# Three gathered and two dense positions per body, four layout banks, and weighted one-hot rows made by ScalarE

### Which function is being tuned?

```
qh = (x @ Wq.T + bq).reshape(-1, H, 2, HALF)
sub_scores = einsum('nhcf,hcef->nhce', qh, keys)        # 128 keys per half
s, idx = top_k(sub_scores, 8)
all_scores = s[:, :, 0, :, None] + s[:, :, 1, None, :]
all_idx = idx[:, :, 0, :, None] * 128 + idx[:, :, 1, None, :]
best_s, best_pos = top_k(all_scores, 8)
indices = take_along_axis(all_idx, best_pos)
x = einsum('nd,nhkd->nhk', q_tok, w_down[indices])
vals = gelu(x) * softmax(best_s)
out = einsum('nhk,nhkd->nd', vals, w_up[indices])
```

### Which lines change?

Bodies have three gathered and two dense positions, so that 28 bodies and two last gathered positions make up the 142; a dense position spreads over 12 steps. Gathered positions go from 96 to 86, dense ones from 46 to 56. The lay-out writes four PSUM banks in turn; the fourth is one of the two that hold the key scores, so TensorE waits for `picked` ahead of it and for the values to be weighed behind it. The second one-hot rows are no longer compared by DVE and scaled by ScalarE: ScalarE makes |e - e2| and from it relu(w - w |e - e2|). The h that is normalised next is loaded into a buffer of its own (`next_h`).

```diff
-GATHERED, DENSE = 4, 2
+GATHERED, DENSE = 3, 2
-PREP_AT, SPLIT_AT = 5, 6
-PLACE_1, PLACE_2 = (2, 3, 5, 6), (3, 5, 6, 8)
-DENSE_PREPARED = {1: (4, 5, 1), 3: (7, 10, 2)}
-DENSE_LOADED = {0: (2, 5), 2: (5, 10)}
+PREP_AT, DENSE_PREP_AT, SPLIT_AT = 5, 1, 6
+PLACE_1, PLACE_2 = (2, 4, 5), (4, 5, 7)
+DENSE_PREPARED = {0: (3, 4, 1), 2: (6, 8, 2)}
+DENSE_LOADED = {1: (4, 8), 2: (7, 9)}
...
-DOWN_AT = {0: 2, 1: 2, 2: 2, 3: 2, 4: 2, 5: 2, 6: 2, 7: 2}
-UP_AT = {8: 2, 9: 2, 10: 2, 11: 2, 12: 2, 13: 2, 14: 2, 15: 2}
-LAY_AT = [15] * ITEMS
-FIRST_HOT_AT = 13
-WEIGHTS_TAKEN = {0: 0, 2 * HEADS: 1}
+DOWN_AT = {0: 3, 1: 3, 2: 3, 3: 3, 4: 2, 5: 2}
+UP_AT = {6: 3, 7: 3, 8: 3, 9: 3, 10: 2, 11: 2}
+LAY_AT = [11] * ITEMS
+FIRST_HOT_AT = 9
+WEIGHTS_TAKEN = {0: 0, HEADS: 1}
...
-        if self.prepared_dense() is not None and head < INDEX:
+        if self.prepared_dense() is not None and DENSE_PREP_AT <= head < DENSE_PREP_AT + INDEX:
...
+        next_h = take(D)
-        pair_weight = take(P // 2)
+        pair_weight, minus_weight, minus_e2 = (take(P // 2) for _ in range(3))
-        G_BANKS = 3
+        lay_ps = work_ps + [m.ps[:, 3, :].rearrange("p (n k) -> p n k", k=P)]
+        G_BANKS = len(lay_ps)
...
+                if head == 7 and w.next_prepares():
+                    for q, phase, is_dense, *_ in w.preparations(5):
+                        if phase == NORM and not is_dense:
+                            act.wait_ge(xn_made, q + 1)
+                    act.dma_start(next_h, hmid[:, w.target(3)[0], :]).then_inc(next_in, 16)
...
-            def scale_hot(w, c):
-                act.wait_ge(hot_made, w.d * ITEMS + (c + 1))
+            def weighted_hot(w, c):
+                if c == 0:
+                    act.wait_ge(coef_made, w.d + 1)
+                if c >= HOT_BUFS:
+                    act.wait_ge(g_made, w.d * (2 * ITEMS) + 2 * (c - HOT_BUFS + 1))
+                hot = [hot2[c % HOT_BUFS][:, i * EXP:(i + 1) * EXP] for i in range(HOT)]
                 for i in range(HOT):
                     t = c * HOT + i
-                    hot = hot2[c % HOT_BUFS][:, i * EXP:(i + 1) * EXP]
-                    last = nc.scalar.activation(hot, hot, ACT.Copy, scale=pair_weight[:, t:t + 1])
+                    last = nc.scalar.activation(hot[i], m.count[:, :], ACT.Abs, bias=minus_e2[:, t:t + 1])
+                last.then_inc(distances, 1)
+                act.wait_ge(distances, w.d * ITEMS + (c + 1))
+                for i in range(HOT):
+                    t = c * HOT + i
+                    last = nc.scalar.activation(hot[i], hot[i], ACT.Relu, bias=pair_weight[:, t:t + 1],
+                                                scale=minus_weight[:, t:t + 1])
                 last.then_inc(hot_scaled, 1)
...
-            def lay_out(w, c):
+            def lay_out(w, c, q):
+                pe.wait_ge(hot_made, w.d * ITEMS + (c + 1))
                 pe.wait_ge(hot_scaled, w.d * ITEMS + (c + 1))
...
-                if c == G_BANKS // 2:
+                if c == 1:
                     pe.wait_ge(dense_read, w.d + 1)
+                    pe.wait_ge(picked, q * 2 + 3)
...
-                        last = pe.matmul(work_ps[(2 * c + side) % G_BANKS][:, i, :],
+                        last = pe.matmul(lay_ps[(2 * c + side) % G_BANKS][:, i, :],
...
+                    if items_at(w, 2 * at - 1):
+                        pe.wait_ge(v_done, w.d * (2 * ITEMS) + (2 * ITEMS + V_CREDIT))
...
             def make_hot(w, c):
-                for hot, row in ((hot1, 0), (hot2, 1)):
-                    last = dve.tensor_tensor(blocks_of(hot[c_buf], HOT), bcast_mid(m.count[:, :], HOT),
-                                             bcast_last(split_ps[:, row, c * HOT:(c + 1) * HOT], EXP), ALU.is_equal)
-                last.then_inc(hot_made, 1)
+                dve.tensor_tensor(blocks_of(hot1[c % HOT_BUFS], HOT), bcast_mid(m.count[:, :], HOT),
+                                  bcast_last(split_ps[:, 0, c * HOT:(c + 1) * HOT], EXP),
+                                  ALU.is_equal).then_inc(hot_made, 1)
...
-                                dve.wait_ge(h_in[b], r * 16 + 16)
-                            normalise(dense_h if is_dense else h_buf[b], pos, b)
+                                dve.wait_ge(next_in, w.tile * 16 + 16)
+                            normalise(dense_h if is_dense else next_h, pos, b)
```

More of the change, by code:

```diff
@@ L769, in enter, with next_prepares @@
         self.d = self.r * DENSE + self.side
+    def next_prepares(self):
+        buf, tail = (self.buf + 1, not self.dense) if self.buf + 1 < GATHERED else (0, self.last)
+        if tail:
+            return buf + 2 < TAIL_POS
+        return not self.last or buf + 2 < GATHERED + TAIL_POS
     def prepared_dense(self):
@@ L799, in preparations @@
             found.append((self.r * ROUND_POS + place, phase, False) + self.target(ahead))
-        if self.prepared_dense() is not None and head < INDEX:
+        if self.prepared_dense() is not None and DENSE_PREP_AT <= head < DENSE_PREP_AT + INDEX:
             q, pos, _ = self.prepared_dense()
-            found.append((q, head, True, pos, GATHERED, None))
+            found.append((q, head - DENSE_PREP_AT, True, pos, GATHERED, None))
         return found
@@ L841, in build_experts @@
         rows_in = [ctx.enter_context(nc.semaphore(f"g_rows_in{h}")) for h in range(HEADS)]
-        (split_step, split_made, split_turned, coef_made, hot_made, hot_scaled, g_made, v_done, s_made,
+        (split_step, split_made, split_turned, coef_made, hot_made, distances, hot_scaled, g_made, v_done, s_made,
          s_taken, up_used, dense_read) = new_semaphores(
-            nc, ctx, "d", "split_step split_made split_turned coef_made hot_made hot_scaled g_made v_done s_made "
+            nc, ctx, "d", "split_step split_made split_turned coef_made hot_made distances hot_scaled g_made v_done s_made "
             "s_taken up_used dense_read")
@@ L850, in build_experts @@
         h_stored = [ctx.enter_context(nc.semaphore(f"h_stored{b}")) for b in range(GATHERED)]
-        dense_in, dense_res_in, dense_stored = new_semaphores(nc, ctx, "h", "dense_in dense_res_in dense_stored")
+        dense_in, dense_res_in, dense_stored, next_in = new_semaphores(
+            nc, ctx, "h", "dense_in dense_res_in dense_stored next_in")
         n_rows, n_v, n_ring = HEADS * TOPK * ROW, EXP * P, CHUNK_RING * CHUNK_BLOCKS * P
@@ L1054, in run @@
                     for c in hot_ahead(w, 2 * at):
-                        scale_hot(w, c)
+                        weighted_hot(w, c)
                     tanh(w, head)
@@ L1070, in _ @@
                 load(b, b)
+            act.dma_start(next_h, hmid[:, 2, :]).then_inc(next_in, 16)
             act.dma_start(dense_h, hmid[:, GATHERED, :]).then_inc(dense_in, 16)
@@ L1073, in _ @@
                 copy_turned(q, to)
+                if q == 1:
+                    act.dma_start(dense_h, hmid[:, GATHERED + 1, :]).then_inc(dense_in, 16)
                 bias_queries(q, 0)
@@ L1192, in run @@
                             dense_down(w, c)
-                        for c in items_at(w, 2 * at):
-                            lay_out(w, c)
                     if earlier(w, head, 2):
@@ L1200, in run @@
                         for c in items_at(w, 2 * at + 1):
-                            lay_out(w, c)
+                            scored_last = [q for q, phase, *_ in preparations if phase == PAIRS_PHASE]
+                            lay_out(w, c, scored_last[0])
                         for c in share(UP_AT, at):
@@ L1316, in take_weights @@
                 dve.wait_ge(split_turned, d + 1)
-                dve.tensor_copy(pair_weight, split_ps[:, 2, :]).then_inc(coef_made, 1)
+                dve.tensor_copy(pair_weight, split_ps[:, 2, :])
+                dve.tensor_scalar(minus_weight, split_ps[:, 2, :], -1.0, None, ALU.mult)
+                dve.tensor_scalar(minus_e2, split_ps[:, 1, :], -1.0, None, ALU.mult).then_inc(coef_made, 1)
             def make_hot(w, c):
-                if c == 0:
-                    dve.wait_ge(coef_made, w.d + 1)
-                c_buf = c % HOT_BUFS
-                for hot, row in ((hot1, 0), (hot2, 1)):
-                    last = dve.tensor_tensor(blocks_of(hot[c_buf], HOT), bcast_mid(m.count[:, :], HOT),
-                                             bcast_last(split_ps[:, row, c * HOT:(c + 1) * HOT], EXP), ALU.is_equal)
-                last.then_inc(hot_made, 1)
+                dve.tensor_tensor(blocks_of(hot1[c % HOT_BUFS], HOT), bcast_mid(m.count[:, :], HOT),
+                                  bcast_last(split_ps[:, 0, c * HOT:(c + 1) * HOT], EXP),
+                                  ALU.is_equal).then_inc(hot_made, 1)
             def weigh_values(w, c):
@@ L1337, in weigh_values @@
                     values = v[:, :, t:t + HOT]
-                    dve.tensor_tensor(values, values, work_ps[n % G_BANKS][:, 0:HOT, :].rearrange("p t b -> p b t"),
```

(10 more changed lines are left out.)

### Where does the old version spend its time?

The page is one execution under the profiler, slowest core; times in us unless marked ns, Lnnn a source line. Parts: engine busy times, 40 slices in busy tenths (PEclk is TensorE's granted clock), DMA queues, the critical chain, the costliest instruction groups (busy, mean ns, idle before and its releaser), DMA issues.

```text
span 8647.9 us, 195572 instructions
## 1 busy us (share of the span) xinstructions
PE 7037.7 (81%) x58801; PEld 6581.2 (76%) x58801; DVE 6317.6 (73%) x32713; ACT 4442.4 (51%) x13578; POOL 6046.6 (70%) x6332
## 2 busy tenths in 40 slices
PE   8876888887888888888888888888888878888864
PEld 8645887887887787788778778778778878877863
DVE  1487777877877877777777777777778778778762
ACT  0243565555555555555555555555655655555542
POOL 0345777777777777777777777777777777777777
PEclk9997887887888888788788888888878878888875
DMA  7424675666666666667667667666656666666753
GB/s 268 181 80 140 219 227 183 216 219 195 203 220 205 196 213 218 187 215 221 188 211 221 197 199 222 207 192 217 219 184 220 219 192 210 219 199 199 226 156 100
DMA packets 597443, 1730.08 MB, mean 200 GB/s; under 512 B 131924, under 2 KB 175576, under 8 KB 596312
## 3 DMA queue, kind: packets, MB, share of 16 engines
q0 software_dynamic: 294912, 805.70, 31.0%
q1 hardware_dynamic: 249408, 877.38, 30.7%
q10 hardware_dynamic: 51992, 33.71, 1.3%
HBM read 1679.04 MB, written 18.61 MB: 196 GB/s over the span
## 4 chain that ended last, share of the span: by engine, by line
PE 60%; DVE 15%; ACT 8%; issue 7%; POOL 3%; ACTq 0%; DVEq 0%; DMA 0%; POOLq 0%
PE ps L1148 17%; PE ps L1172 13%; PE ps L1133 13%; PE ps L1162 11%; DVE big L1338 5%; PE ps L1114 4%; POOL big L949 3%; PE ps L1104 3%; ACT scratch L1039 2%; ACT big L1014 2%; DVE scratch L1243 2%; ACT scratch L966 2%; ACT scratch L1022 2%; DVE big L1359 1%; DVE scratch L1238 1%
## 5 line engine op out<-in xcount | busy, mean ns | idle before, releaser
L949 POOL DMA_INDIRECT big<-in_table,scratch x6144 | 5855.3, 953 | 2107.7 <-issue 1925.8
L1148 PE MATMUL ps<-scratch 64*128 64x128 f32 x11776 | 1460.2, 420 | 671.7 <-DVE big L1338 564.7
L1148 PEld LDWEIGHTS ps<-scratch 64*128 64x128 f32 x11776 | 1271.0, 311 | 856.3 <-issue 767.2
L1039 ACT ACTIVATE scratch<-ident,scratch 128x128 f32<-128x128 f32 x6144 | 1874.0, 391 | 30.3 <-PE ps L1172 12.9
L1359 DVE CUSTOM_DVE_ANT_0 big<-big,scratch 128x128 f32<-128x128 f32 x6144 | 1369.2, 286 | 704.7 <-DMA big<-in_table,scratch 704.7
L1172 PE MATMUL ps<-big,scratch 128*128 128x128 f32 x12288 | 1656.8, 293 | 143.0 <-ACT scratch L1039 120.6
L1133 PE MATMUL ps<-scratch,big 128*128 128x128 f32 x11776 | 1510.0, 283 | 245.3 <-ACT big L1014 160.6
L1172 PEld LDWEIGHTS ps<-big,scratch 128*128 128x128 f32 x12288 | 1574.5, 208 | 166.1 <-ACT scratch L1039 120.7
L1133 PEld LDWEIGHTS ps<-scratch,big 128*128 128x128 f32 x11776 | 1406.8, 196 | 316.6 <-ACT big L1014 204.6
L1022 ACT ACTIVATE scratch<-scratch 128x128 f32<-128x128 f32 x2944 | 929.8, 390 | 1060.5 <-DVE scratch L1325 1060.5
L1338 DVE TENSOR_TENSOR big<-big,ps 128x512 f32<-128x512 f32 x1472 | 945.9, 684 | 662.0 <-PE ps L1148 661.9
(11 more groups left out here) (104 smaller groups left out, 5044.9 us busy)
## 6 DMA issues: line engine op xcount, KB each, us to landing
big<-in_down_t SPq DMA_DIRECT2D x736, 512.0 KB
big<-in_up_t SPq DMA_DIRECT2D x736, 512.0 KB
big<-in_table,scratch POOLq DMA_INDIRECT x6144
big<-in_x_main SPq DMA_DIRECT2D x144, 512.0 KB, 5.1
scratch<-hmid ACTq DMA_DIRECT2D x188, 64.0 KB
out_h<-scratch ACTq DMA_DIRECT2D x142, 64.0 KB
big<-scratch SPq DMA_DIRECT2D x35, 256.0 KB, 2.3
scratch<-big SPq DMA_DIRECT2D x35, 256.0 KB, 2.3
```

The source lines that it names most:

```text
L949: pool.indirect_dma_start(out=rows[:, k, :], out_offset=None, in_=table, in_offset=bass.IndirectOffsetOnAxis(ap=experts[w.buf][:, k:k + 1] ...
L1039: last = nc.scalar.activation(diag[:, i * P:(i + 1) * P], m.ident[:, :], ACT.Copy, scale=value[:, i:i + 1])
L1148: last = pe.matmul(work_ps[(2 * c + side) % G_BANKS][:, i, :], hot1[c % HOT_BUFS][part, i * EXP:(i + 1) * EXP], hot2[c % HOT_BUFS][part, i ...
```

### How fast was the old version?

| | before |
|---|---|
| median of 3 runs | 8645.46 us (8645.14 to 8645.91) |
| the profiled execution, its own time | 8649.67 us |
| its span | 8647.9 us |
| busy: TensorE matmul, weight load | 7037.7 us (81%), 6581.2 us (76%) |
| busy: DVE, ScalarE, GpSimd | 6317.6 us (73%), 4442.4 us (51%), 6046.6 us (70%) |
| lay-out matmuls (line 1148), first and last start | 809.9 us and 8286.4 us |
| HBM, mean over the span | 196 GB/s |
| granted TensorE clock, mean | 0.843 |

### What was expected?

With GpSimd off the path, TensorE was to set the end, ScalarE the lay-out's rate: first lay-out at 795 us, 55 intervals of 137 us (7535), last lay-out 39, drain 196, together 8565 us; range 8380 to 8860.

### Faster or slower?

Change in run time: +8.6%.

The changed kernel takes 9390.13 us (median of 4 runs, 9376.48 to 9400.33) against 8645.68 us (4 runs, 8645.14 to 8649.39): 1.086 times as long, 95% interval 1.084 to 1.088. 744 us were added.

The account below looks back on a forecast made before the run.

Parts of the forecast that it names:

- the first lay-out at 795 us: Start of the forecast sum: the time before the first lay-out, put at 795 us.
- a drain of 196 us: After the last lay-out: 358 us less two gathered positions of 81 us each, put at 196 us.
- break-even: Time per half body at which the changed kernel would equal the kernel before, put at 138.5 us.
- half body: One dense position and its share of gathered ones; forecast after the change as 93 + 39 + 5 = 137 us.
- ScalarE sets the rate: In the lay-out: four distances and four weighted rows cost ScalarE about 2.6 us per item, 39 us with start and end.
- The lay-out gains 6 us: Lay-out falls from 45 us to 39 us, not by half, because ScalarE sets the rate.
- GpSimd's pacing: Before, GpSimd's gathers (162 of 165 us between lay-outs) and TensorE's path pace each other; after, GpSimd's 122 us are off the path.
- 5 us of stalls: Outside the lay-out, per half body: stalls estimated to remain once GpSimd no longer paces, against 12 us of idle before.
- TensorE is busy 93 us outside the lay-out: Per half body: 104 us busy, less 8.6 us for half a gathered position and 2.5 us for half a preparation.
- The strongest way to slower: Idle is mostly preparation chains and ScalarE delays the lay-out: 10 us of stalls, 142 us per half body, 8840 us.

### Why was the prediction wrong?

The prediction had 8565 us, slightly faster; measured were 9390 us. Its frame was near: the first lay-out at 795 us (812 in the trace), then 55 half bodies, the last lay-out, and a drain of 196 us (184; the 358 us of the kernel before that it started from are 361 there). By that frame the break-even is 138.5 us per half body, the time in which one dense position goes through its lay-out, its up stage and the next one's down stage. The half body was forecast at 137 us and is 151.6; 55 x 14.6 = 803 us is nearly the whole miss of 825. Of the 14.6 us, 1.8 lie in the lay-out, 5.5 in TensorE's busy time outside it and 7.3 in its idle time there.

**The main cause of the slowdown is that ScalarE alone makes the weighted rows.** With only these rows put back, both one-hot rows compared by DVE and the second scaled by ScalarE, the changed kernel takes 8776 us: 614 of the 744 us are gone. The swap of gathered for dense positions is a second cause, not much smaller, and the two make each other worse. With only the split put back to four and two positions the changed kernel takes 8839 us, with split and rows put back 8451. So the rows cost 388 us at four and two positions and 614 at three and two; the swap costs 325 us with the rows on DVE, 551 with them on ScalarE, and 644 with the rows on DVE and three banks (8646 to 9290). The four banks are a gain, 195 us in the body of four and two, together with the buffer for the next h, which no run separates. Without ScalarE's rows the change would still have been 1.4% slower than the kernel before, not faster.

Step by step:

- *In the lay-out ScalarE sets the rate, 2.6 us per item, 39 us in all.* Right in kind, a little small: 2.86 us and 40.8 us. The sum took 1.28 us for the four relus as for the four distances; they take 1.65. The relu has two operands from memory, a scale and a bias, and takes 482 ns against 387 for an activation with one. The page "ScalarE: Activation LUTs" of the Trainium skill, section "What ACT_TABLE_LOAD costs", puts each such operand at about 93 ns; the trace agrees with 95.
- *The lay-out gains 6 us.* It gained 3.8 (44.6 to 40.8). What was not seen is the price of the alternative. With four banks and rows by DVE the lay-out takes 35.5 us, since DVE's four instructions repeat every 2.39 us. Compared with the kernel before, the rows on ScalarE look like a gain; compared with what the banks alone give, they lose 5.3 us. The same page of the Trainium skill, section "Rules for kernel authors", gives relu and multiplication to VectorE, not ScalarE, with a figure for bf16. No run here puts either on VectorE; in the float32 of these runs one comparison by DVE for four rows (0.68 us) and four scalings by ScalarE (1.28 us) stand against eight activations (2.86 us).
- *With GpSimd's pacing gone, 5 us of stalls remain outside the lay-out.* This is the step that failed. That GpSimd was busy or issuing for 162 of 165 us was read as pacing. With half the gathers left out of the kernel before, the half body went from 165.2 to 164.5 us and TensorE's idle time outside the lay-out from 14.2 to 14.0. So that idle time was not GpSimd's doing, and most of it stayed: 12.3 us after the change, 9.2 with the rows put back. DVE did wait for gathered rows, 705 us in all; with half the gathers it waited 19, and the half body was almost the same.
- *TensorE is busy 93 us outside the lay-out.* It is busy 98.5 us, as a mean over all half bodies. The forecast took 8.6 and 2.5 us off the 104 us of one half body, one of the shorter kind; the mean of the kernel before is 106.4, and it fell by 7.9 us. With the rows put back it is 96.4, so about 2 us of the 5.5 go with the rows.
- *The strongest way to slower: the preparations' chains stay, and ScalarE, with more to do just ahead of the lay-out, holds it up.* ScalarE's part was right, and the whole priced too low, at 8840 us. In one traced half body the chain of waits leaves TensorE for 9.85 us while ScalarE makes the three items ahead, 24 activations where it made 12. Over the whole execution TensorE waits 296 us ahead of down chunks for ScalarE to take scores out of their banks; with the rows put back it waits 12 us (161 in the kernel before). The down stage lost two of its eight sums of gathered rows and still grew from 58.9 to 59.8 us; with the rows put back it is 56.2, 3.65 us less. What the remaining 9.2 us of idle time wait for was not tested; that it is the preparations' chains is not shown.

The clock may have a part too. In the lay-out after, the granted clock is 0.62 and an item's 16 matmul instructions take 2.08 us, at the lower level of 1.2 GHz for most of it; TensorE pauses 0.77 us per item there. With the distances left out the lay-out ran at 1.00, the same 16 in 1.16 us, and the time fell to 8218 us. In the changed kernel itself this is not what sets the item: ScalarE goes from item to item without a pause, and TensorE waits. It may be a cost in the stage behind. The granted clock of the up stage is 0.93 in the mean after the change, 0.97 with the rows put back and 1.00 without the distances, and the stage takes 50.9, 49.4 and 48.0 us; that this is the clock alone was not isolated. The page "TensorE: Matmul & The Clock Gate" of the Trainium skill, Part 1, ties the clock to how busy TensorE has been. The two lay-out windows do not decide it: TensorE is busy 69% of the one at 0.62 and 68% of the one at 1.00, though it makes an item every 2.86 us in the first and every 1.79 us in the second.

### What carries over to other kernels?

An engine that is never idle need not pace anything: ask who would be released if it were faster, and by how much, before an estimate rests on that; here halving GpSimd's work saved 0.6 us of 165 per half body. When two parts of a change speed up the same stage, price each against the stage as the other leaves it. With four banks DVE made an item with both comparisons in 2.39 us, so moving one of them to ScalarE gained nothing and cost 5.3 us per lay-out; whether it would have helped with three banks, no run shows. Work that is given to an engine also delays what that engine does next for others: the rows made ahead of the lay-out kept scores in their banks, and TensorE waited. And whether positions should move between two ways of computing them is settled by a break-even per body: 138.5 us per half body here, against 141.1 with the cheaper rows and 151.6 as the change was made.

### What did the runs show that was not expected?

Four DVE instructions of 128x512, each 0.68 us when alone, repeat every 2.39 us, 0.60 each. An activation of 128x128 takes 387 ns with one operand per partition and 482 with two. In the kernel before, GpSimd's 1.27 us per gather, 162 us per half body, set no end but stood 3 us behind the path that did; with four banks in the body of four and two the half body is 160.7 us, and only 4.5 of the 8.9 us that the lay-out lost came through. The two half bodies of a body are not alike: 145.1 and 158.3 us after the change, 161.9 and 168.6 before.
